# LSTM state kept as even and odd positions and in twelve classes, with the cell product on VectorE

### What is the reference?

```python
def _L3_gnn_ref(x, adj, Wg0, bg0, Wg1, bg1, Wih, Whh, bih, bhh):
    h = jax.nn.relu(jnp.einsum('ts,bsh->bth', adj, x @ Wg0 + bg0))
    h = jax.nn.relu(jnp.einsum('ts,bsh->bth', adj, h @ Wg1 + bg1))
    Bv, Tv, Hd = h.shape
    for p in range(1, MAX_SKIP + 1):
        nw = Tv // p
        wins = h[:, :nw * p, :].reshape(Bv * nw, p, Hd)
        last = _lstm_last(Wih[p - 1], Whh[p - 1], bih[p - 1], bhh[p - 1], wins)
        idx = jnp.arange(nw) * p + (p - 1)
        h = h.at[:, idx, :].set(last.reshape(Bv, nw, Hd))
    return h
# a step of _lstm_last:
#   g = x_t @ Wih.T + h @ Whh.T + bias;  i, f, gg, o = split(g)
#   c = sigmoid(f) * c + sigmoid(i) * tanh(gg);  h = sigmoid(o) * tanh(c)
```

### What does the change do?

The state h is kept in two layouts instead of one. For p = 1 and p = 2 it lies as even positions and odd positions, each a run of 256 per batch. For p = 3 and p = 4 it lies in twelve classes of positions modulo 12, each a run of 86 (43 of each of two batches, with four pad positions a batch). The second ReLU writes the first layout. The last unit of p = 2 writes its new h straight into the odd classes, and ScalarE copies the even positions into the even classes, the high part after unit 2 and the low part after unit 3. A unit of p = 3 or p = 4 then reads whole classes (344 and 258 columns in place of 340 and 256). The final sum of the high and low parts puts the positions back in natural order. The product of input and cell gates moves from GpSimd to VectorE. Some tiles (rows, gates, tc) move into a scratch tensor that is free by then, and TensorE's wait for the gate banks is made once for the gates that it covers.

```diff
+    CLASSES = 12
+    SLOTS = -(-N // CLASSES)
+    HALF = CLASSES * SLOTS // 2
+    WIDE = CLASSES * SLOTS
+    PAIRED = PAIR * SLOTS
...
-                self.h = sb_split(ctx, n + "h", [P, PAIR, N])
+                self.h = sb_split(ctx, n + "h", [P, 2, PAIR, HALF])
+                self.by_class = sb_split(ctx, n + "by_class", [P, CLASSES, PAIRED])
...
-        def windows(part, unit):
-            _, _, bs, ts = columns(unit)
-            return part[:, bs, ts]
...
+        def width_of(unit):
+            p = unit[0]
+            return N if p <= 2 else CLASSES // p * PAIRED
+
+        def state(s, part, unit):
+
+            p, t, b, _ = unit
+            if p == 1:
+                return part(s.h)[:, :, b, 0:N // 2]
+            if p == 2:
+                return part(s.h)[:, t, :, 0:N // 2]
+            return part(s.by_class)[:, t:t + CLASSES - p + 1:p, :]
...
+        def classes_of(part, parity):
+
+            return part[:, parity:CLASSES:2, :].rearrange("p j (b k) -> p b k j", b=PAIR)
...
+        def grouped(ap):
+            return ap.rearrange("p (b k j) -> p b k j", b=PAIR, j=CLASSES // 2)
+
+        def spread(part, b):
+
+            return part[:, :, b, 0:N // 2].rearrange("p t w -> p w t")
...
+                def copy_evens(s, u, part):
+                    act.wait_ge(s.h_lo, UN * u + 2)
+                    act.wait_ge(s.has_h_full, u + 1)
+                    act.activation(classes_of(part(s.by_class), 0), grouped(as_f32(part(s.h))[:, 0, :, :].rearrange("p b n -> p (b n)")),
+                                   ACT.Copy).then_inc(s.evens, 1)
...
                     for s, n in ORDER:
                         lstm_step(s, u, n)
+                        if n == 2:
+                            copy_evens(s, u, hi_of)
+                        if n == 3:
+                            copy_evens(s, u, lo_of)
...
-                    for s, n in ORDER:
-                        if n in later:
-                            lstm_product(s, u, n)
...
-                    x = Split(windows(s.h.hi, unit), windows(s.h.lo, unit))
+                    x = Split(state(s, hi_of, unit), state(s, lo_of, unit))
...
+                    if p == 3 and t == 0:
+                        pe.wait_ge(s.evens, 2 * u + 2)
                     for g in gates_of(t):
                         users = [k for k in range(n) if g in gates_of(UNITS[k][1])]
-                        if users:
+                        if users and (p == 1 or t > 0 or g == OUTPUT):
...
+                    dve.wait_ge(s.gates_read, READS * u + before[n] + 2)
+                    dve.tensor_tensor(s.gates[:, CELL, 0:width], s.gates[:, INPUT, 0:width], s.gates[:, CELL, 0:width],
+                                      ALU.mult).then_inc(s.added, 1)
                     dve.wait_ge(s.gates_read, READS * u + before[n] + 3)
                     dve.tensor_tensor(c, c, s.gates[:, FORGET, 0:width], ALU.mult).then_inc(s.kept, 1)
...
-                    if t == p - 1:
-                        tc_w, o_w = by_batch(s.tc, unit), by_batch(s.gates[:, OUTPUT, :], unit)
-                        hi, lo = windows(s.h.hi, unit), windows(s.h.lo, unit)
+                    tc_w, o_w = tc, o
+                    if last_of_two(unit):
+                        tc, o = s.tc, s.gates[:, OUTPUT, :]
+                        tc_w, o_w = grouped(tc), grouped(o)
+                        hi, lo = classes_of(s.by_class.hi, 1), classes_of(s.by_class.lo, 1)
+                    elif t == p - 1:
+                        tc_w, o_w = like_state(tc, unit), like_state(o, unit)
+                        hi, lo = state(s, hi_of, unit), state(s, lo_of, unit)
...
-                    dve.tensor_tensor(s.h_full, as_f32(s.h.hi[:, :, :]).rearrange("p b n -> p (b n)"),
-                                      as_f32(s.h.lo[:, :, :]).rearrange("p b n -> p (b n)"), ALU.add).then_inc(s.has_h_full, 1)
+                    natural = s.h_full.rearrange("p (b k c) -> p c b k", b=PAIR, c=CLASSES)
+                    hi, lo = (as_f32(x)[:, :, :].rearrange("p c (b k) -> p c b k", b=PAIR) for x in (s.by_class.hi, s.by_class.lo))
+                    dve.tensor_tensor(natural, hi, lo, ALU.add).then_inc(s.has_h_full, 1)
...
-                    relu_rest(s0, u, 1, s0.h.hi, s0.h.lo)
+                    relu_rest(s0, u, 1, lambda b: spread(s0.h.hi, b), lambda b: spread(s0.h.lo, b))
```

More of the change, by code:

```diff
@@ L1440, in _ @@
                     dve.tensor_copy(bias1[:, :], bank_b[0][:, :])
+        spare = Y2.rearrange("p b n -> p (b n)")
+        SHARE = (PAIR + GATES + 1) * WIDE
         class Stream:
@@ L1446, in __init__ @@
                 self.banks = (bank_a, bank_b)[s]
-                self.rows = sb(ctx, n + "rows", [P, PAIR, KT, D])
-                self.h = sb_split(ctx, n + "h", [P, PAIR, N])
+                at_0 = s * SHARE
+                self.h_full = spare[:, at_0:at_0 + PAIR * WIDE]
+                self.rows = self.h_full[:, 0:PAIR * N].rearrange("p (b k d) -> p b k d", b=PAIR, k=KT)
+                at_0 += PAIR * WIDE
+                self.gates = spare[:, at_0:at_0 + GATES * WIDE].rearrange("p (g n) -> p g n", g=GATES)
+                at_0 += GATES * WIDE
+                self.tc = spare[:, at_0:at_0 + WIDE]
+                self.h = sb_split(ctx, n + "h", [P, 2, PAIR, HALF])
+                self.by_class = sb_split(ctx, n + "by_class", [P, CLASSES, PAIRED])
                 self.agg = sb_split(ctx, n + "agg", [P, PAIR, N])
@@ L1452, in __init__ @@
                 self.step = self.h1.view("p b k d -> p (b k d)")
-                self.gates = sb(ctx, n + "gates", [P, GATES, N])
-                self.full = self.gates[:, 0:2, :]
+                self.full = self.gates[:, 0:2, 0:N]
                 self.c = sb(ctx, n + "c", [P, N])
-                self.tc = sb(ctx, n + "tc", [P, N])
-                self.h_full = self.rows[:, :, :, :].rearrange("p b k d -> p (b k d)")
                 self.ln = Norm(sb, ctx, sem, passed, n + "ln3", self.rows[:, :, :, :].rearrange("p b k d -> p k b d"), KT)
@@ L1476, in __init__ @@
                 self.has_h_full = sem(n + "has_h_full")
+                self.has_pads = sem(n + "has_pads")
+                self.evens = sem(n + "evens")
                 self.out_filled = sem(n + "out_filled")
@@ L1481, in phase_c, with like_state, halves, last_of_two @@
         streams = [Stream(s) for s in range(STREAMS)]
[L1483 to L1487, removed]
-        def windows(part, unit):
-            _, _, bs, ts = columns(unit)
-            return part[:, bs, ts]
-        def by_batch(ap, unit):
-            n, nb, _, _ = columns(unit)
-            return ap[:, 0:nb * n].rearrange("p (b n) -> p b n", b=nb)
+        def width_of(unit):
[8 more added lines that the diff above has]
+            return part(s.by_class)[:, t:t + CLASSES - p + 1:p, :]
+        def like_state(ap, unit):
+            p = unit[0]
+            flat = ap[:, 0:width_of(unit)]
+            return flat.rearrange("p (a n) -> p a n", a=2 if p <= 2 else CLASSES // p)
+        hi_of = lambda x: x.hi
+        lo_of = lambda x: x.lo
+        def classes_of(part, parity):
+            return part[:, parity:CLASSES:2, :].rearrange("p j (b k) -> p b k j", b=PAIR)
+        def halves(ap):
+            return ap.rearrange("p (b n) -> p b n", b=PAIR)[:, :, 0:N // 2]
+        def grouped(ap):
+            return ap.rearrange("p (b k j) -> p b k j", b=PAIR, j=CLASSES // 2)
+        def spread(part, b):
+            return part[:, :, b, 0:N // 2].rearrange("p t w -> p w t")
+        def last_of_two(unit):
+            return unit[0] == 2 and unit[1] == 1
         UN = len(UNITS)
@@ L1518, in relu @@
                         act.wait_ge(s.has_full, 2 * PAIR * u + PAIR * n + b + 1)
-                        act.activation(dst[:, b, :], s.full[:, b, :], ACT.Relu).then_inc(s.relu_hi, 1)
+                        act.activation(dst(b), s.full[:, b, :] if n == 0 else s.full[:, b, :].rearrange("p (w t) -> p w t", t=2),
+                                       ACT.Relu).then_inc(s.relu_hi, 1)
                 def lstm_step(s, u, n):
                     p, t, _, _ = UNITS[n]
-                    width = columns(UNITS[n])[0] * columns(UNITS[n])[1]
+                    width = width_of(UNITS[n])
                     if n == 0:
@@ L1529, in lstm_step @@
                         act.wait_ge(s.gates_full, READS * u + before[n] + m + 1)
-                        act.activation(s.gates[:, g, 0:width], s.banks[g][:, 0:width], ACT.Tanh if g == CELL else ACT.Sigmoid,
+                        dst, src = s.gates[:, g, 0:width], s.banks[g][:, 0:width]
+                        if g == OUTPUT and last_of_two(UNITS[n]):
+                            dst, src = halves(s.gates[:, g, :]), like_state(s.banks[g], UNITS[n])
+                        act.activation(dst, src, ACT.Tanh if g == CELL else ACT.Sigmoid,
                                        bias=gate_bias[:, p - 1, g:g + 1]).then_inc(s.gates_read, 1)
                     act.wait_ge(s.has_c, UN * u + n + 1)
```

(68 more changed lines are left out.)

### Where does the old version spend its time?

How to read it: one execution, slowest core, us unless ns; L and a number is a source line. 1 busy time by engine, 2 the same in 40 slices (tenths; PEclk the granted TensorE clock), 3 DMA queues, 4 the chain that set the end, 5 groups by cost and what they waited for, 6 DMA issues and landing times. The chain is left out here.

```text
span 1256.2 us, 17125 instructions
## 1 busy us (share of the span) xinstructions
PE 1142.4 (91%) x5373; PEld 909.4 (72%) x5373; DVE 868.8 (69%) x2125; ACT 567.7 (45%) x1101; POOL 127.5 (10%) x138
## 2 busy tenths in 40 slices
PE   6899999999999999868978898999899989998997
PEld 5777877777777777757853785788568856896686
DVE  6737677676767776698855867657765777566556
ACT  2324453536363534353557545443654354434443
POOL 0001020202010110110000110111011011110011
PEclk9999999999999999988989999999899999999999
DMA  6000000000000000000000300001000100010001
GB/s 176 9 1 1 1 0 0 0 0 0 0 0 0 0 1 0 1 1 1 0 1 1 68 1 1 1 1 34 0 0 0 33 0 0 0 33 1 1 1 34
DMA packets 27543, 12.56 MB, mean 10 GB/s; under 512 B 7152, under 2 KB 26480, under 8 KB 27504
## 3 DMA queue, kind: packets, MB, share of 16 engines
q1 hardware_dynamic: 27504, 12.09, 3.7%
HBM read 7.89 MB, written 4.19 MB: 10 GB/s over the span
## 5 line engine op out<-in xcount | busy, mean ns | idle before, releaser
L1530 ACT ACTIVATE s_gates<-bank_b,gate_bias 128x512 f32<-128x512 f32 (+2 forms) x156 | 75.8, 564 | 55.6 <-PE bank_b L1622 55.4
L1530 ACT ACTIVATE s_gates<-bank_a,gate_bias 128x512 f32<-128x512 f32 (+2 forms) x156 | 75.7, 563 | 52.8 <-PE bank_a L1622 52.7
L1719 DVE TENSOR_TENSOR s_c<-s_c,s_gates 128x256 f32<-128x256 f32 (+2 forms) x48 | 42.4, 884 | 76.6 <-ACT s_gates L1530 76.6
L868 DVE TENSOR_TENSOR Y<-bank_a,Y 128x512 f32<-128x512 f32 x48 | 33.1, 690 | 87.9 <-PE bank_a L44 87.9
L165 POOL TENSOR_TENSOR ln_rstd<-ln_var,pow_half 128x8 f32<-128x8 f32 (+1 forms) x24 | 39.4, 1642 | 503.9 <-DVE ln_var L159 503.9
L1735 DVE TENSOR_TENSOR s_h_hi<-s_tc,s_gates 128x512 fp32r<-128x512 f32 (+2 forms) x88 | 50.6, 575 | 51.0 <-ACT s_tc L1533 51.0
L1566 POOL TENSOR_TENSOR s_gates<-s_gates 128x256 f32<-128x256 f32 (+2 forms) x48 | 44.9, 935 | 396.0 <-ACT s_gates L1530 396.0
L1533 ACT ACTIVATE s_tc<-s_c 128x512 f32<-128x512 f32 (+2 forms) x88 | 45.2, 514 | 86.3 <-DVE s_c L1722 52.0
L741 ACT ACTIVATE Y<-Y,neg_max 128x512 f32<-128x512 f32 x64 | 46.1, 721 | 78.7 <-DVE neg_max L909 76.5
L173 ACT ACTIVATE Y<-X,ln_shift,ln_rstd 128x128 f32 (+1 forms) x128 | 51.0, 482 | 34.9 <-POOL ln_shift L167 34.9
L572 PE MATMUL bank_b<-ident,Y 128*128 128x128 f32 x320 | 46.0, 280 | 14.4 <-ACT Y L741 7.1
(11 more groups left out here) (365 smaller groups left out, 3274.6 us busy)
## 6 DMA issues: line engine op xcount, KB each, us to landing
X<-in_x_dram SPq DMA_DIRECT2D x16, 256.0 KB, 4.0
out_dram<-X SPq DMA_DIRECT2D x16, 256.0 KB, 2.5
adj_rows<-in_adj_dram SPq DMA_DIRECT2D x1, 1024.0 KB, 5.6
lstm_raw<-in_L_gnn_Whh_dram SPq DMA_DIRECT2D x1, 768.0 KB, 7.9
w_raw<-in_L_gnn_W_dram SPq DMA_DIRECT2D x2, 128.0 KB, 2.1
wg_raw<-in_L_gnn_Wg_dram SPq DMA_DIRECT2D x2, 64.0 KB, 5.1
bg_raw<-in_L_gnn_bg_dram SPq DMA_DIRECT2D x2, 64.0 KB, 3.6
w_raw<-in_L_gnn_w_dram SPq DMA_DIRECT2D x1, 64.0 KB, 5.2
```

The lines of the kernel that those rows point to most:

```text
L1530: act.activation(s.gates[:, g, 0:width], s.banks[g][:, 0:width], ACT.Tanh if g == CELL else ACT.Sigmoid, bias=gate_bias[:, p - 1, g:g + 1] ...
L1719: dve.tensor_tensor(c, c, s.gates[:, FORGET, 0:width], ALU.mult).then_inc(s.kept, 1)
```

### What were the times without the change?

| | |
|---|---|
| median of 3 runs (lowest to highest) | 1260.7 us (1260.26 to 1260.95) |
| profiled execution: its own time, its span | 1258.09 us, 1256.2 us |
| TensorE busy | 1142.4 us, 91% of the span |
| VectorE busy | 868.8 us, 69% |
| ScalarE busy | 567.7 us, 45% |
| GpSimd busy | 127.5 us, 10% |
| mean granted TensorE clock | 0.966 of full speed |

### Faster or slower?

The edit saved 5.0% of the run time.

| | before | after |
|---|---|---|
| median (lowest to highest) | 1260.49 us (1260.26 to 1260.95) | 1196.53 us (1194.61 to 1199.65) |
| ratio after / before, 95% interval | | 0.9495 [0.9474, 0.9515] |
| span of the profiled execution | 1256.2 us | 1194.1 us |
| TensorE busy | 1142.4 us, 91% | 1058.9 us, 89% |
| VectorE busy | 868.8 us, 69% | 882.9 us, 74% |

The kernel is 64 us faster. The first view is the matmuls of the kernel after by shape, 700 us to the end (xcount | busy us, mean ns). The first three rows are p = 2, the others p = 4; wih marks a window of h or a class, whh the packed step (the h of the step before, kept as one run). bank_a belongs to the first stream, bank_b to the second.

The account below looks back on a forecast made before the run. The prediction took TensorE's matmul rate to bound the last layer's LSTM stage. Each of four groups would go from 91 to about 79 us, 12 us a group, 48 us in all, giving 1213 us, range 1186 to 1238 us.

Parts of the forecast that it names:

- the stride of TensorE's reads: LSTM stage, last layer: a strided window doubles a column's price, 634 against 391 ns at 512 columns; packing removes this.
- Not all of TensorE's saving arrives: LSTM stage: TensorE alone would save 33 us a group, about 134 in all; 12 a group expected, ending at 79 us.
- two floors near 65 us: LSTM stage after the change: TensorE would need 58 us a group, VectorE about the same, plus normalising and sum of h.
- the stage before: LSTM stage of one group before the change, put at 91 us by the forecast's own estimate.
- the 40 us from which it read the loads: Stretch of the LSTM stage with TensorE busy 38.6 of 40.0 us, VectorE 25.4 and ScalarE 20.0.
- The costs of the new layout: Per group: scattered writes add 2 to 4 us, even-class copies 3 to 4 us on ScalarE, mostly in slack.
- The product on VectorE: Product moved from GpSimd adds about 6 us of VectorE a group; forget product, 738 towards 425 ns, returns about 5.
- The way to be slower: TensorE's idle gaps lower its granted clock for over half the stage, doubling those matmuls: about 1275 us; chance of slower 0.04.

### Why was the prediction right, and where its size was off?

The forecast was a gain of 48 us, to 1213 us with a range of 1186 to 1238 us. The gain was 64 us: 1260.49 to 1196.53 us, ratio 0.9495 [0.9474, 0.9515].

**Main cause: the stride of TensorE's reads.** With nothing changed in the kernel before but that the matmuls of p = 2, 3 and 4 (windows of that many positions) read packed columns of h (from the wrong positions, so the values are not the LSTM's), it took 1188.3 us against 1259.3 us, ratio 0.9432 [0.9416, 0.9448]. The LSTM stage of a group (one of four, from its first LSTM matmul on) fell from 98.4 to 82.0 us, the length that it also has with the whole change. The writes of h kept their stride in that run, so it is the reads. The forecast took the price from two rows, 634 ns for a strided window of 512 columns and 391 ns for a packed operand of the same size, and said that packing brings the first down to the second. At full clock it did: 397 ns, and at 256 (then 258) columns 414 to 285 ns.

The starts of neighbouring matmuls in the timeline before say the same. Strided ones of 512 columns (wih) follow each other at 0.45 us and packed ones (whh) at 0.23 us, in a stretch where the granted clock was 1.00, its level of 2.4 GHz:

```profile
1040.75 0.63 PE L42 MATMUL bank_a<-s_h_hi,wih_t_hi 128*128 128x512 f32 x1
1041.20 0.63 PE L43 MATMUL bank_a<-s_h_lo,wih_t_hi 128*128 128x512 f32 x1
...
1042.59 0.39 PE L1618 MATMUL bank_a<-s_h_hi,whh_t_hi 128*128 128x512 f32 x1
1042.81 0.39 PE L1619 MATMUL bank_a<-s_h_hi,whh_t_lo 128*128 128x512 f32 x1
```

So it was not the clock. The Trainium skill ("Advanced Engine Details and Errata", section SBUF Cachelines) says that two hits on a line of 16 bytes absorb the latency, and that stride tolerance depends on the type. By that a stride of two float32 would be free. It was not: p = 2 has stride 2 and doubled like p = 3 and p = 4, and the measurement decides.

**Not all of TensorE's saving arrives: right in kind, its end in part by luck.** The forecast said that TensorE alone could save 33 us a group, 134 us in all, and that VectorE, with the tanh of ScalarE between its operations, would stop the stage at 79 us. It stopped at 79 to 82 us. But the 79 was set above two floors near 65 us with no sum between, and TensorE's floor was too low: its busy time in the third group's stage fell by 20 us, from 90.7 to 70.9, not to the forecast's 58. A part of that is the granted clock, which fell from 0.95 to 0.88; by an estimate from these clocks and the lengths of 98.4 and 82.1 us, time at half speed cost 5 us more than before. VectorE's load in the stage hardly moved, 64.5 us before and 65.4 us after, as forecast. In p = 3 after the change VectorE's queue, from one unit's first product to the next one's, shows no idle time but for the tanh:

```profile
1036.75 0.51 DVE L1769 TENSOR_TENSOR Y<-Y 128x344 f32<-128x344 f32 x1
1037.18 0.51 DVE L1772 TENSOR_TENSOR s_c<-s_c,Y 128x344 f32<-128x344 f32 x1
1037.72 0.52 DVE L1775 TENSOR_TENSOR s_c<-s_c,Y 128x344 f32<-128x344 f32 x1
1038.80 0.52 DVE L1793 TENSOR_TENSOR s_h_hi<-Y 128x344 fp32r<-128x344 f32 x1 [0.56 <-ACT Y L1579]
1039.35 0.52 DVE L1795 TENSOR_TENSOR Y<-Y 128x344 f32<-128x344 f32 x1
1039.90 0.52 DVE L1797 TENSOR_TENSOR s_h_lo<-Y,s_h_hi 128x344 fp32r<-128x344 f32 x1
1040.34 0.51 DVE L1769 TENSOR_TENSOR Y<-Y 128x344 f32<-128x344 f32 x1
```

Such a unit, one step of p = 3, takes 3.59 us on VectorE with its tanh, and its 24 matmuls about 3.8 us on TensorE at full clock. With one operation of VectorE in each unit cut to one column the kernel took 1181.7 us, 15 us less. The part of p = 1 and p = 2 lost 2.6 us a group; p = 3 and p = 4 lost 0.9 us, as ScalarE then waited 7.0 us for TensorE there where it had waited 3.5 us. With small matmuls in TensorE's waits as well, which hold its clock at 1.00 in p = 3 and p = 4, these lost another 2.7 us a group. So VectorE with the tanh paces the first part, and in the second VectorE and TensorE at its lowered clock are nearly tied.

**The term that was mis-sized: the stage before.** The forecast put it at 91 us, an estimate without its working, and took all of that as TensorE's time. The trace has TensorE busy for 90.7 us of that stage, so as TensorE's time the figure was right, but the stage lasted 98.4 us. In the other 7.7 us TensorE waited, 4.6 us of it for the new h at the first unit of p = 2. The forecast could not see this in the 40 us from which it read the loads: they lie wholly in p = 3 and p = 4. The end of the stage was forecast at 79 us, 0 to 3 us off. So each group was given 12 us of gain where 16 to 19 us came, 70 us in all instead of 48.

**The costs of the new layout: named, and too small.** The forecast had 2 to 4 us of VectorE a group for scattered writes. The rows give 4.9 us a group: over the four groups the rest of the ReLU went from 21.7 to 28.2 us, writing the high and low parts of h into the odd classes (odd positions, grouped modulo 12) cost 18.0 us where the packed form of that size at 0.69 us each would cost 11.1 us, and the sum of h went from 9.8 to 16.1 us, together about 20 us. ScalarE's copies of the even positions took 18.6 us, 4.7 us a group where 3 to 4 were forecast, and its scattered ReLU 7.6 us more than before, which the forecast did not price by itself. By the spans 8 of the 70 us were lost outside the stage: the last layer began 2.1 us later in the profiled execution, which is not the change's doing; the first stage began another 3.0 us later, in a stretch with the clearing of the pads; and two of the three stretches between stages, where the scattered ReLU stands, grew by 1.5 us. Which operation there cost how much was not tried. With packed reads alone, and none of these costs, the kernel was 8 us faster than with the whole change.

**The product on VectorE: an even trade, worth a little.** The forecast was 6 us more of VectorE a group, and about 5 us back from the forget product. The products took 23.8 us in all, and the forget products fell from 42.4 to 23.8 us. In the kernel before, where TensorE was busy for 95% of p = 3 and p = 4, the move alone gave 3 us (ratio 0.9976 [0.9966, 0.9986]); taken back in the kernel after, it cost 9 us (1205.2 us). The forget product took 738 ns beside GpSimd and 421 ns without it. The Trainium skill ("SBUF — State Buffer", section SBUF: two separate sides) has VectorE and GpSimd share a pair of ports that one of them holds for a whole instruction. The trace before fits this: a forget product that started 0.32 us into a GpSimd product of 0.74 us took 0.69 us and ended 0.27 us behind it. That the hold lasts the whole instruction it does not show.

**The way to be slower did not come.** The forecast feared that TensorE's gaps would lower its granted clock enough to double most of the matmuls, and put that at 1275 us without a sum. The clock of the stage did fall, from 0.95 to 0.88, with stretches at the lower level of 1.2 GHz behind TensorE's waits for h (0.50 from 1027.5 to 1030.5 us of the profiled execution, behind a wait of 2.6 us). With small matmuls put into those waits the clock of the stage was 0.98 and the kernel took 1194.8 us, ratio 0.9485 [0.9469, 0.9501], the same as without them. That does not make the slow clock free. Over the four groups p = 3 and p = 4 took 187.7 us in place of 194.4 us, and p = 1 and p = 2 took 136.5 us in place of 129.5 us, as the small matmuls were still running when the new h was there. So the lower clock costs the kernel after about 7 us in p = 3 and p = 4, and 11 us with VectorE's operation cut (180.0 for 190.9 us). What it costs in p = 1 and p = 2 stays open.

### What carries over to other kernels?

Compare a matmul that reads through a stride with one of the same size that reads packed, in the same trace: here the stride doubled the price of a column, and storing the state by residue class gained 70 us in the LSTM stages and lost about 6 us outside them, with all its scattered writes and copies. Take the length of a stage from the timeline and not from the busy time of the engine that paces it, or the waits that shrink with it are missed. When one engine's work is cut this far, look at the queue of the next engine for back-to-back operations: that is the new pace, or ties with it. And when an edit leaves the time as it was, time its parts: here the same total hid 7 us gained in one part and 7 us lost in another.

### What did the hardware show that was not expected?

GpSimd's disturbance of VectorE moves with the order of the work. In the kernel before it fell on the forget product alone (738 ns at 256 columns; the low part of h took 476 ns, and 474 ns without GpSimd's product). With packed reads and the product still on GpSimd, the forget product took 507 ns and the low part of h 730 ns, and the slowdown did not get smaller: 18.5 us before (forget products 42.4 us where the adds of the same sizes took 23.9), then about 27 us (6.8 on the forget products, 20.0 on the low parts, 70.7 against 50.7 us). VectorE's writes with stride 2 were free (the high part of h with 512 columns took 693 ns on average with a quarter of these writes in every second place, the packed product of the same size 692 ns), while writes in larger steps were not: 1143 ns for 516 columns into the classes. Steps of 3 and 4 were not free either: with GpSimd out of the way the high part of h took 551 ns at 340 columns and 475 ns at 256, with a third and a quarter of them in such steps, against 512 and 425 ns for the packed product.
